# Attention and mixture of experts in one kernel: q and k laid out in DRAM per batch in matmul row order, the expert search and the experts moved along the step grid

## What was changed

Four things change together. q and k are projected, split and stored per batch of 256 tokens instead of per chunk of 512; each of the three parts is stored as soon as it is made, three times over, so that DRAM holds all 72 rows in the order in which the matmul wants them. A half batch is then loaded with 2 DMAs instead of 6. Only batches 0 and 1 are made in the opening; batches 2 to 7 are made in steps 1 to 18, one every third step. The first six natural units run ahead of the search, the search starts behind them with 3 rounds in the lead, two rounds a step in steps 0 to 11 and one in steps 12 to 14; marking moves from step 11 to step 15. The first expert moves from step 19 to 23, and experts follow each other every 7 steps. The stores of the gather table and of the bias sum are cut in four and spread over steps 1 to 8.

```diff
-        qk_dram = nc.dram_tensor("qk_parts", (2, PARTS, 2, P // 2, TOKENS), BF16).ap()
+
+        qk_rows = nc.dram_tensor("qk_rows", (B, 2, PARTS * PARTS, P, S), BF16).ap()
...
-        qk_parts = sb("qk_parts_sb", [P, CHUNKS, 2, PARTS, CHUNK], BF16)
+        qk_f = sb("qk_f", [P, 2, 2, S])
+        qk_rest = sb("qk_rest", [P, 2, 2, S])
+        qk_parts = sb("qk_parts_sb", [P, 2, 2, PARTS, S], BF16)
...
-        BITS_SETUP = 6
-        BIT_STEPS = (2, 1, 2, 1, 2, 1, 2, 1, 1, 1, 1, 0)
-        assert BITS_SETUP + LEAD + sum(BIT_STEPS) == BITS
-
-        MARK, RANK, PLACE, SPREAD, SLOT_META = 11, 13, 14, 15, 16
-        FIRST_EXPERT = 19
-        SPACING = 8
-
-        FIND, SCALE, TURN, GATE_UP, GATED, DOWN, SCATTER = -1, 5, 6, (7, 9), (8, 10), 11, 12
+        LEAD_BITS = LEAD - HALF_STEPS
+        BIT_STEPS = (2,) * 12 + (1,) * 3
+        assert LEAD_BITS + sum(BIT_STEPS) == BITS
+
+        MARK, RANK, PLACE, SPREAD, SLOT_META = 15, 17, 18, 19, 20
+        FIRST_EXPERT = 23
+        SPACING = 7
+
+        FIND, SCALE, TURN, GATE_UP, GATED, DOWN, SCATTER = -2, 5, 6, (7, 9), (8, 10), 11, 12
+
+
+        QK_EVERY, QK_FIRST = 3, 1
+
+        def qk_at(n, s, after):
+
+            b, r = divmod(STEPS * n + s - QK_FIRST - after, QK_EVERY)
+            return b + 2 if r == 0 and 0 <= b < B - 2 else None
...
+            def store_part(n, i):
+
+                for t in range(2):
+                    rows = qk_rows[n, t].rearrange("(i j) r t -> i r j t", i=PARTS)[i] if t == 0 else \
+                        qk_rows[n, t].rearrange("(i j) r t -> j r i t", i=PARTS)[i]
+                    sp.dma_start(rows, qk_parts[:, n % 2, t, i, :].unsqueeze(1).broadcast_to([P, PARTS, S])
+                                 ).then_inc(parts_out[n % 2], 16)
...
             def load_qk(n, half):
 
-                tok = slice(n * S, (n + 1) * S)
+                sp.wait_ge(parts_out[n % 2], 32 * PARTS * (n // 2 + 1))
                 heads = slice(8 * half, 8 * half + 8)
-                for i in range(PARTS):
-                    rows = slice(i * PARTS * D, (i + 1) * PARTS * D)
-                    q = qk_dram[0, i, half].rearrange("(d h) t -> d h t", d=D)[:, :, tok]
-                    sp.dma_start(q_aug[rows, n % 2, heads],
-                                 q.unsqueeze(0).broadcast_to([PARTS, D, 8, S])).then_inc(qk_in[n % 2][half], 16)
-                    k = qk_dram[1, :, half].rearrange("j (d h) t -> j d h t", d=D)[:, :, :, tok]
-                    sp.dma_start(k_aug[rows, n % 2, heads], k).then_inc(qk_in[n % 2][half], 16)
+                for t, aug in ((0, q_aug), (1, k_aug)):
+                    rows = qk_rows[n, t].rearrange("c (a d h) t -> a c d h t", a=2, d=D)[half]
+                    sp.dma_start(aug[0:KS, n % 2, heads], rows).then_inc(qk_in[n % 2][half], 16)
...
-            for c in range(CHUNKS):
-
-                sp.wait_ge(part2_up, c + 1)
-                for t in range(2):
-                    sp.dma_start(qk_dram[t].rearrange("g a r t -> (a r) g t")[:, :, c * CHUNK:(c + 1) * CHUNK],
-                                 qk_parts[:, c, t]).then_inc(parts_out[c], 16)
-                if c == 0:
-
-                    sp.wait_ge(parts_out[0], 32)
-                    load_qk(0, 0)
-                    load_qk(0, 1)
-            load_qk(1, 0)
-            load_qk(1, 1)
-            for c in range(1, CHUNKS):
...
+            for n in range(2):
+                for i in range(PARTS):
+                    store_qk(n, i)
+                load_qk(n, 0)
+                load_qk(n, 1)
...
+                    for i in range(PARTS):
+                        if qk_at(n, s, 1 + i) is not None:
+                            store_qk(qk_at(n, s, 1 + i), i)
...
+                    if 1 <= g < 1 + CHUNKS:
+                        store_table(g - 1)
+                    elif g < 1 + 2 * CHUNKS and g > 0:
+                        store_acc(g - 1 - CHUNKS)
+                    elif g in (1 + 2 * CHUNKS, 2 + 2 * CHUNKS):
+                        load_experts(g - 1 - 2 * CHUNKS)
...
-            def last_part(c):
-
-                pool.wait_ge(part1_up, c + 1)
-                pool.tensor_tensor(qk_parts[:, c, :, 2], qk_rest[:, c % 2], qk_parts[:, c, :, 1],
+            def last_part(n):
+
+                pool.wait_ge(part1_up, n + 1)
+                pool.tensor_tensor(qk_parts[:, n % 2, :, 2], qk_rest[:, n % 2], qk_parts[:, n % 2, :, 1],
                                    ALU.subtract).then_inc(part2_up, 1)
 
-            for c in range(CHUNKS):
-                last_part(c)
+            last_part(1)
...
+                    if qk_at(n, s, 2) is not None:
+                        last_part(qk_at(n, s, 2))
...
             take_xT(0)
+            act.wait_ge(qk_ps, 1)
+            act.wait_ge(w_in, 80)
+            act.wait_ge(bq_up, 1)
+            scale_q(0, tr_ps[0][:, 0:S])
+            first_part(0)
             take_xT(1)
-            take_qk(0)
-            first_part(0)
+            second_part(0)
+            act.wait_ge(qk_ps, 3)
+            scale_q(1, pv_ps[:, 0:S])
+            take_k(1, pv_ps[:, S:2 * S])
+            first_part(1)
             take_xT(2)
+            second_part(1)
             take_xT(3)
-            second_part(0)
             act.wait_ge(gate_step, 2)
             act.activation(exped[:], shifted[:], ACT.Exp).then_inc(gate_exp, 1)
...
+                    b = qk_at(n, s, 0)
+                    if b is not None:
+                        act.wait_ge(qk_ps, b + 2)
+                        scale_q(b, ff_ps[0][:, 0:S])
+                        take_k(b, ff_ps[0][:, S:2 * S])
+                        first_part(b)
+                    if qk_at(n, s, 1) is not None:
+                        second_part(qk_at(n, s, 1))
...
+            def take_first_k():
+
+                dve.wait_ge(qk_ps, 2)
+                dve.tensor_scalar(qk_f[:, 0, 1], tr_ps[1][:, 0:S], bqk_sb[:, 1:2], None, ALU.add).then_inc(k_f_up, 1)
+
+            def rest(n):
+
+                dve.wait_ge(part0_up, n + 1)
+                if n >= 2:
+                    dve.wait_ge(part2_up, n - 1)
+                dve.tensor_tensor(qk_rest[:, n % 2], qk_f[:, n % 2], qk_parts[:, n % 2, :, 0],
                                   ALU.subtract).then_inc(rest_up, 1)
+
+            def last_part_first_batch():
+
+                dve.wait_ge(part1_up, 1)
+                dve.tensor_tensor(qk_parts[:, 0, :, 2], qk_rest[:, 0], qk_parts[:, 0, :, 1],
+                                  ALU.subtract).then_inc(part2_up, 1)
...
             find_stats(0)
-            for c in range(CHUNKS):
-                if c + 1 < CHUNKS:
-                    find_stats(c + 1)
-                normalize(c)
+            find_stats(1)
+            normalize(0)
+            dve.wait_ge(w_in, 80)
+            dve.tensor_scalar(bq_scaled[:], bqk_sb[:, 0:1], INV_SQRT_D, None, ALU.mult).then_inc(bq_up, 1)
+            normalize(1)
+            find_stats(2)
+            take_first_k()
+            normalize(2)
+            rest(0)
+            find_stats(3)
+            last_part_first_batch()
+            normalize(3)
...
-            for v in range(LEAD):
-                search_step(BITS_SETUP + v)
-                if v == 1:
-                    rest(3)
...
+            take_vg(0)
+            make_bits()
+            take_vg(1)
+            rest(1)
+            take_vg(2)
+            take_vg(3)
+            shift_logits()
+            max_unit(0, 0)
+            make_scores()
+            for v in range(1, HALF_STEPS):
                 max_unit(0, v)
-                if v == HALF_STEPS - 1:
-                    split_m(0, 0)
+            split_m(0, 0)
+            dve.wait_ge(scT_ps, 1)
+            dve.tensor_copy(scoresT[:], misc_ps[:, 0:P]).then_inc(search, 1)
+            dve.wait_ge(bits_up, 3)
+
+            for v in range(HALF_STEPS, LEAD):
+                search_step(v - HALF_STEPS)
+                max_unit(0, v)
...
+                    if qk_at(n, s, 1) is not None:
+                        rest(qk_at(n, s, 1))
...
-            def project_qk(c):
-                pe.wait_ge(xT_up, c + 1)
-                if c == 0:
-                    pe.wait_ge(w_in, 80)
-                else:
-                    pe.wait_ge(q_f_up, c)
-                    pe.wait_ge(k_f_up, c)
-                for t in range(2):
-                    pe.matmul(tr_ps[t][:], wqk_sb[:, t, :], xnT[:, c * CHUNK:(c + 1) * CHUNK],
-                              start=True, stop=True).then_inc(qk_ps, 1)
+            def project_qk(n, q_ps, k_ps):
+
+                tok = slice(n * S, (n + 1) * S)
+                pe.matmul(q_ps, wqk_sb[:, 0, :], xnT[:, tok], start=True, stop=True, skip_group_check=True)
+                return pe.matmul(k_ps, wqk_sb[:, 1, :], xnT[:, tok], start=True, stop=True, skip_group_check=True)
+
+            def project_first_qk():
+
+                pe.wait_ge(xT_up, 1)
+                pe.wait_ge(w_in, 80)
```

(172 more changed lines are left out.)

22 lines of the change are left out of this document (1 added, 21 removed).

## The program it belongs to

```python
xn = layernorm(x)                                   # (8, 256, 128)
# attention: 16 heads of 8, causal
h = xn @ W1 + b1; q, k, v = split(h)
w = softmax(mask(q @ k.T / sqrt(8)))
attn = (w @ v) @ Wp + bp
# experts: each takes the 512 tokens that score highest for it
scores = softmax(xn @ wg)                           # 2048 tokens x 8 experts
top_scores, token_idx = top_k(scores.T, 512)
routed = xn[token_idx] * top_scores
y = (silu(routed @ w1) * (routed @ w3)) @ w2        # hidden width 256
ffn = zeros.at[token_idx].add(y)
out = x + attn + ffn
```

## Where the time went without the edit

| | before |
|---|---|
| time, median of 3 runs | 280.8 us (277.85 to 282.68) |
| profiled execution: time, span | 278.1 us, 276.4 us |
| mean granted TensorE clock | 0.835 |
| PE, DVE, ACT, POOL busy | 74%, 70%, 40%, 54% of the span |
| one masking of GpSimd (`probs`), mean of 84 | 626 ns |
| one scatter, one gather of GpSimd, means of 32 | 1601 ns, 972 ns |
| one row maximum on VectorE (`row_m`), mean of 96 | 685 ns |
| one remainder of q and k on VectorE (512 tokens) | 1498 ns |
| packets of the hardware queue for q, k and the plain loads and stores | 37939 |

### Profiler output for the unedited kernel

The page is one execution under the profiler, slowest core; times in us unless marked ns, Lnnn a source line. Parts: engine busy times, 40 slices in busy tenths (PEclk is TensorE's granted clock), DMA queues, the critical chain, the costliest instruction groups (busy, mean ns, idle before and its releaser), DMA issues.

```text
span 276.4 us, 4622 instructions
## 1 busy us (share of the span) xinstructions
PE 203.5 (74%) x1606; PEld 127.6 (46%) x1625; DVE 192.3 (70%) x524; ACT 111.6 (40%) x205; POOL 149.8 (54%) x183
## 2 busy tenths in 40 slices
PE   0777432457886697697896999769959999699760
PEld 0553111124444454455464566545735666456440
DVE  4967679979864896596585858664858586638533
ACT  1164711003241335445344556343535563434730
POOL 5721338202221428248868869875787699850710
PEclk9998955555555777999799999995999999869995
DMA  6103126522952213224735646545355354130356
GB/s 187 31 0 116 59 67 222 192 66 65 295 168 63 65 46 87 73 67 64 133 59 136 81 112 95 92 88 108 61 131 82 112 90 84 31 30 4 28 119 199
DMA packets 44026, 26.31 MB, mean 95 GB/s; under 512 B 2435, under 2 KB 43491, under 8 KB 44003
## 3 DMA queue, kind: packets, MB, share of 16 engines
q1 hardware_dynamic: 37939, 21.49, 26.0%
q0 software_dynamic: 5632, 4.33, 14.5%
q10 hardware_dynamic: 432, 0.20, 0.2%
HBM read 17.31 MB, written 8.45 MB: 93 GB/s over the span
## 4 chain that ended last, share of the span: by engine, by line
PE 27%; DMA 20%; DVE 20%; POOL 14%; issue 9%; ACT 4%; SPq 2%; POOLq 1%; DVEq 0%; ACTq 0%
DMA xg<-token_table,tok_index 7%; DMA q_aug<-mT 6%; POOL expert_sum L478 6%; PE gate_ps L1139 4%; POOL probs L487 4%; PE up_ps L1141 4%; DVE row_m L835 4%; DVE cand L725 3%; PE pv_ps L1102 3%; POOL xg L466 3%; PE tr_ps L1080 3%; DMA k_aug<-qk_parts 2%; PE nat_ps L1062 2%; DVE xn L647 2%; DMA sums<-expert_sum 2%
## 5 line engine op out<-in xcount | busy, mean ns | idle before, releaser
L487 POOL TENSOR_SCALAR_AFFINE_SELECT probs<-probs 128x256 f32<-128x256 f32 (+1 forms) x84 | 52.5, 626 | 66.9 <-ACT probs L595 66.5
L835 DVE TENSOR_REDUCE row_m<-nat_ps 128x2 f32<-128x512 f32 (+1 forms) x96 | 64.8, 685 | 29.6 <-PE nat_ps L1062 23.2
L595 ACT ACTIVATE probs<-tr_ps 128x512 f32<-128x512 f32 x96 | 57.1, 597 | 68.1 <-PE tr_ps L1080 36.6
L478 POOL DMA_INDIRECT expert_sum<-y_sb,tok_index x32 | 51.2, 1601 | 13.7 <-ACT y_sb L566 6.9
L466 POOL DMA_INDIRECT xg<-token_table,tok_index x32 | 31.1, 972 | 5.9 <-issue 4.4
L1080 PE MATMUL tr_ps<-q_aug,k_aug 75*128 75x256 bf16 x128 | 27.5, 301 | 8.6 <-DMA q_aug<-mT 8.4
L1062 PE MATMUL nat_ps<-k_aug,q_aug 72*128 72x256 bf16 x128 | 29.6, 319 | 0.0
L1102 PE MATMUL pv_ps<-probs,v_aug 128*32 128x256 f32 x256 | 23.9, 451 | 0.3 <-DVE probs L896 0.3
L988 PE MATMUL up_ps<-count,same 128*128 128x1 bf16 x30 | 5.8, 192 | 20.4 <-DVE cmp L708 20.4
L438 POOL TENSOR_TENSOR qk_parts_sb<-qk_rest,qk_parts_sb 128x1024 bf16<-128x1024 f32 x4 | 8.5, 2135 | 21.2 <-ACT qk_parts_sb L534 21.2
L1058 PE MATMUL nat_ps<-causal,ident 128*128 128x256 bf16 x64 | 19.9, 311 | 0.0
(11 more groups left out here) (149 smaller groups left out, 380.4 us busy)
## 6 DMA issues: line engine op xcount, KB each, us to landing
q_aug<-qk_parts SPq DMA_DIRECT2D x48, 96.0 KB
k_aug<-qk_parts SPq DMA_DIRECT2D x48, 96.0 KB
qk_parts<-qk_parts_sb SPq DMA_DIRECT2D x8, 384.0 KB, 4.9
w_sb<-w SPq DMA_DIRECT2D x24, 128.0 KB
token_table<-xn SPq DMA_DIRECT2D x1, 1088.0 KB, 8.4
x_nat<-x SPq DMA_DIRECT2D x4, 256.0 KB, 3.5
expert_sum<-x_bias SPq DMA_DIRECT2D x1, 1024.0 KB, 9.9
xg<-token_table,tok_index POOLq DMA_INDIRECT x32
```

The costliest lines, as they stand in the source:

```text
L478: pool.indirect_dma_start(out=acc[:, :], out_offset=bass.IndirectOffsetOnAxis(ap=tok_index[:, e, s:s + 1], axis=0), in_=y_sb[:, e % 2, s, ...
L487: pool.affine_select(out=v, in_=v, compare_op=ALU.is_ge, fill=0.0, base=0, pattern=[[0, heads], [1, P]], channel_multiplier=-1).then_inc(p ...
L595: act.activation(probs[:, s % 6, :], tr_ps[s % 2][:], ACT.Exp).then_inc(exp_up, 1)
L835: dve.tensor_reduce(dst, nat_ps[v % 2][:].rearrange("p (h k) -> p h k", h=heads), AX_X, ALU.max).then_inc(nat_max, 1)
```

## Timing with the edit

The edit cost 10.0% of the run time.

| | before | after |
|---|---|---|
| time, median | 280.5 us (277.85 to 282.68) | 304.29 us (302.64 to 305.7) |
| ratio, 95% interval | | 1.0999 (1.0903 to 1.1094) |
| span of the profiled execution | 276.4 us | 303.9 us |
| mean granted TensorE clock | 0.835 | 0.761 |
| PE, DVE, ACT, POOL busy | 74%, 70%, 40%, 54% | 75%, 62%, 38%, 50% |

The account below looks back on a forecast made before the run. Bounds: q and k's return from DRAM, then VectorE's search, then nearly full TensorE with experts, and two chains at the end. Opening gains 17 us, given back by step 15; 3 to 6 us saved after: 276.5 us, range 269.5 to 284.

Parts of the forecast that it names:

- The opening ends 17 us earlier: Before step 0: with conversions, loads and nine rounds removed, step 0 starts near 42 us instead of 59.4, a gain of 17.
- The first natural unit: In the opening: put near 23 us, but the search starts near 36 because VectorE must first make the scores.
- nine search rounds: Opening, between the first units: nine rounds removed, at about 1.5 us each in the kernel before.
- The search for the experts' thresholds, with two rounds a step, gives it all back: Early steps: twelve more rounds cost 15 to 17 us, remainders about 3; step 15 again near 94, between 92 and 97.
- From there the expert work is the same, only denser: From step 15: seven steps per expert instead of eight; TensorE idle time and part of the tail save 3 to 6 us.
- The strongest way to the other side: Two rounds a step take over 4 us, gathers and scatters meeting hold up masks: 287 us; slower by over 2%, chance 0.17.

## Looking back

### Why the prediction was wrong

**The main cause is the spacing of seven steps between experts; in the traces its cost is waits of TensorE, nearly all at operations that write one PSUM bank, and time at half clock.** With the spacing alone put back to eight, the changed kernel took 286.74 us instead of 304.29; with the spacing alone set to seven, the kernel before took 304.82 us, against 278.52 beside it. From the first expert's first gather to the last scatter, TensorE's waits at that bank, `misc_ps`, sum to 25.2 us in the changed kernel and to 18.6 with the spacing put back, to 28.1 in the kernel before with spacing seven and to 16.0 with its own eight.

The prediction had the time go from 280.8 to 276.5 us, and gave a slower kernel a chance of 0.17. Its steps (a step of the kernel is one of the 96 units of attention, a period the time from one expert's first gather to the next one's):

- *The opening ends 17 us earlier.* Right: step 0's first product came at 43.6 us instead of 59.4, 15.8 us earlier. The first natural unit (scores for the row maxima) was put at 23 us and came at 29.3, because the projections of v and the logits stood ahead of it, one of which waited 3.73 us for VectorE. Of the nine search rounds that the prediction took out ahead of step 0, three stayed there; TensorE's part of them starts at 38.2, 39.9 and 41.2 us.
- *The search for the experts' thresholds, with two rounds a step, gives it all back; step 15 stands again at about 94 us.* Right: step 15's exponential started at 95.2 us after the change and at 93.7 before. The new work in these steps (making q and k for six batches) was not separated from the rounds.
- *From there the expert work is the same, only denser, and 3 to 6 us of idle time are saved.* This is the step that failed. It took TensorE's idle time as slack that a denser plan fills, so that a step less in a period would be time less. Instead TensorE idled 27.7 us of the expert stretch after the change, where it had idled 22.5. Seven periods, from the first gather of the first expert to that of the last, took 126.4 us with eight steps in each before, 127.4 with seven after, and 127.1 when the changed kernel got its eight steps back. The step that left the period came back as waits and as half clock, and the attention steps were still to be done at the end, when the experts had finished.
- *Where the time went.* From the first gather to the end of the last scatter, at spacing 7 and at spacing 8 of the changed kernel, TensorE idled 27.7 and 20.2 us, and some 36 and 16 us passed at half clock (an estimate from the mean clocks, 0.11 / 0.5 of 165.0 and 0.05 / 0.5 of 155.7). That is 7.5 us more of waiting, and at half the speed the 20 us more at half clock cost 10. Together they exceed the 8.5 us of full-speed work that left the stretch with the missing steps (busy time less half of the time at half clock: 119.1 and 127.6), so that the stretch became 9.3 us longer with less in it. The steps that are left for the end, at 1.2 GHz from 282 us on, cost most of the rest: from the end of the last scatter to the end of the span there were 20 us, against 13 at spacing 8.
- *Why these waits.* The attention repeats every 12 steps, and an expert every 8 or 7. At spacing 8 the two meet in only three ways, repeated every 24 steps; at spacing 7 the pattern repeats only after 84 steps, so the eight experts start at eight different places of the twelve. That such meetings cost time at an unchanged density is shown by the kernel before with its first expert at step 18 instead of 19: same spacing, same work, and 295.58 us against 278.88. TensorE's waits there, as in the changed kernel, are for `misc_ps`, the one PSUM bank in which row maxima, ranks, routed rows, down products and attention result take turns, or for VectorE's input to it. In the changed kernel the waits that spacing 7 adds over spacing 8 are for VectorE's work on attention: 8.9 us instead of 4.3 for the split of the row maxima, 6.2 instead of 2.9 for the attention result.
- *Neighbouring experts meet as well.* In the kernel before with spacing seven, the largest new wait is another: seven times an expert's row transposes stand in one step with the next expert's ranks, in the same bank, and wait for VectorE to read these, 11.8 us in all. That is nearly all by which TensorE's list of waits grew, 12.0 us, and seven periods took 137.4 us there. The changed kernel with the spacing put back to eight has this meeting too, because its ranks are made a step earlier; it paid 7.4 us for it, and was faster all the same. Whether density adds anything of its own at spacing 7, and whether a second bank would take the waits away, no run shows.
- *The strongest way to the other side: two rounds a step, and gathers and scatters that meet on GpSimd, 287 us.* The place was right (the expert stretch), the engine wrong, and the size far too small. With the scatters moved five steps on, so that one step of four met a gather instead of two, the kernel took 307.34 us, no less. GpSimd was busy 113.13 of 165.0 us of the stretch.
- *Left out altogether: the price of the later start.* The experts begin four steps later on a grid whose early steps did not become shorter, so four steps run without expert work beside them. In the kernel before, marking and experts moved four steps on cost 5.7 us (284.59 against 278.88).

So of the 24 us some 17.6 are the spacing's (304.29 less 286.74). The rest is 6 to 8 us, by which kernel before one compares with (280.5 or 278.52), and most of it is the later start, 5.7 us (281.94 to 286.71 against 274.02 to 282.04). The shares hold in this order only: in the kernel before, spacing seven alone costs 26.3 us. The new layout of q and k, the earlier opening, the search with two rounds a step and the ranks one step earlier (`FIND`, from -1 to -2 in the diff) cancel each other as far as these runs resolve; none was run alone. How the 17.6 us divide among the kinds of wait was not settled: with the transpose of the maxima moved one step on, its waits went, others on the same bank came for them, and the time was 310.08 us (301.17 to 313.28).

The Trainium skill's page "Perfetto Trace Analysis", section "Optimizing Tensor Performance", asks that independent matmul groups rotate through different PSUM banks so that reading one overlaps the next. The trace agrees from the other side: the groups that share one bank are where TensorE waits, 25.2 of 26.4 us, though some of these waits are for an input and not for the bank. A second bank for them was not tried: the kernel declares eight banks, and each has a use already.

### What to carry to other kernels

When two periodic plans are interleaved on engines that work in order, the spacing decides which small jobs meet in a step, and a spacing that shares a factor with the other period has few meetings, which can be looked at one by one. The spacing also decides where one round of the plan meets the next round of the same plan, and such a meeting is paid every time. Before making such a plan denser, ask whether the period follows the work or the waits: a period that stays at 18 us with one step less in it, as in the changed kernel, or grows to 19.6, as in the kernel before with spacing seven, is not set by the sum of the engines' busy times. And earlier starts are worth something only up to the next thing in the chain, here a search whose rounds follow one another on VectorE and TensorE.

### What the hardware showed that was not expected

Short waits can cost TensorE twice. Behind the wait of 3.41 us at 180.1 us its granted clock averaged 0.55 in the next 6.5 us, where it had been 1.00; a pair of matmuls for `gate_ps` took 2.01 us at 186.2 us in the chain of waits, and 0.91 at 192.2 with the clock at 1.00 again. Not every wait is paid so. In the kernel before, a wait of 2.80 us was followed by 6.6 us at full clock (TensorE's timeline, then the window from there):

```profile
207.41 0.63 PE L1129 MATMUL misc_ps<-ident,xg_scaled 128*128 128x128 f32 x4 [2.80 <-DVE o_nat L875]
207.40:214.00 6.60, 6.56 (x52) 3.98 (x53) 5.77 (x11) 3.46 (x7) 5.08 (x7) 1.00 0.59 83
```

What made the difference no run shows. Over the expert stretch the kernel before spent about 19 us at 1.2 GHz, with its spacing set to seven about 42 (both worked out from the mean clock). The Trainium skill describes such a pattern on the page "TensorE: Matmul & The Clock Gate", section "A second HAM failure mode: psum-queue depth-cycling": TensorE idles briefly between groups of matmuls, the clock goes back and forth between its two levels, and throughput falls although single matmuls look normal in between. The traces here agree in the clock's going back and forth, with the numbers above; here the groups share one bank.
